# Expert layer: PSUM banks released at VectorE's read of them, and the experts summed by three additions of halves

## The diff under test

TensorE's wait ahead of a tile is no longer for `y_taken` (the addition to X of the tile two before) but for a count of `x_chain`: the eighth step of that tile's chain, the product of the two banks with `wsel`, the last read of its banks. For the first two tiles there is no wait. The sum over the 8 experts, one reduction over a strided view, is now three additions: 4 experts + 4 experts in place, 2 + 2 in place, and 1 + 1 into YB. The chain has 11 counts a tile instead of 9. Ahead of the recurrence one memset is split into two.

```diff
--- before.py
+++ after.py
@@ -390,7 +390,8 @@
             for c in range(NCH):
                 for t in range(TPC):
 
-                    pe.wait_ge(y_taken, c * TPC + t + 1)
+                    if c * TPC + t >= 2:
+                        pe.wait_ge(x_chain, (c * TPC + t - 2) * 11 + 8)
                     b0 = 3 * (t % 2)
                     for half in range(2):
                         nc.tensor.matmul(bank(b0 + half), ones16[:], bd16[:, half * CH:(half + 1) * CH], start=True, stop=False)
@@ -865,7 +866,7 @@
             with dve.Fori(0, NCH) as c:
                 for t in range(TPC):
                     b0 = 3 * (t % 2)
-                    link = Chain(dve, x_chain, (c * TPC + t) * 9)
+                    link = Chain(dve, x_chain, (c * TPC + t) * 11)
                     dve.wait_ge(y_ready, c * TPC + t + 1)
                     link.step(v.scalar_tensor_tensor(lg[:], bank(b0 + 2)[:, 0:NE], 1.0 / SCALE_W, bg[:], ALU.mult, ALU.add))
                     v.tensor_reduce(nmx[:], lg[:], AX.X, ALU.max, negate=True).then_inc(lg_ready, 1)
@@ -878,8 +879,11 @@
                     link.step(v.tensor_reduce(cm[:], cand[:], AX.X, ALU.max))
                     link.step(v.scalar_tensor_tensor(wsel[:], cand[:], cm[:], pr[:], ALU.is_equal, ALU.mult))
 
-                    link.step(v.tensor_tensor(YW, psum[:, b0:b0 + 2, :].rearrange("p b (e c) -> p (b e) c", c=P), wsel[:].unsqueeze(2).to_broadcast([P, NE, P]), ALU.mult))
-                    link.step(v.tensor_reduce(YB[:, 0, :], YW.rearrange("p e c -> p c e"), AX.X, ALU.add))
+                    link.step(v.tensor_tensor(YW, psum[:, b0:b0 + 2, :].rearrange("p b (e c) -> p (b e) c", c=P),
+                                              wsel[:].unsqueeze(2).to_broadcast([P, NE, P]), ALU.mult))
+                    link.step(v.tensor_tensor(YW[:, 0:4, :], YW[:, 0:4, :], YW[:, 4:8, :], ALU.add))
+                    link.step(v.tensor_tensor(YW[:, 0:2, :], YW[:, 0:2, :], YW[:, 2:4, :], ALU.add))
+                    link.step(v.tensor_tensor(YB[:, 0, :], YW[:, 0, :], YW[:, 1, :], ALU.add))
                     row = X[:, bass.ds(c * TPC + t, 1), :].rearrange("p o d -> p (o d)")
                     v.tensor_tensor(row, row, YB[:, 0, :], ALU.add).then_inc(y_taken, 1)
                     dve.wait_ge(y_taken, c * TPC + t + 3)
@@ -970,7 +974,7 @@
 
             layernorm(range(NT - TPC, NT))
 
-            for part, value in ((TZ[:, :, 1:2], ROUND_H), (TZ[:, :, 3:4], ROUND_H), (OZ[:, :, 1:2], -1.0), (OZ[:, :, 3:4], 1.0),
+            for part, value in ((TZ[:, :, 1:2], ROUND_H), (TZ[:, :, 3:4], ROUND_H), (OZ[:, 0, 1:2], -1.0), (OZ[:, 1, 1:2], -1.0), (OZ[:, :, 3:4], 1.0),
                                 (h_high[:, 0, 0:1], 0.0), (h_high[:, 1, 0:1], 0.0)):
                 chain.step(v.memset(part, value))
             v.memset(hc[:, 0:1], 0.0).then_inc(cell_ready, 1)
```

## What the kernel has to compute

```python
x = x + _L0_gnn_ref(_layernorm(x), adj, Wq, Wk)              # attention over a graph
x = x + _L0_ffn_ref(_layernorm(x)[None], W1, b1, Wg, bg, Wd, bd)[0]
x = x + _L1_gnn_ref(_layernorm(x), adj, W_fc, b_fc, w_att, b_att)
x = x + _L1_ffn_ref(_layernorm(x)[None], U_i, V_i, ...)[0]   # recurrence over 2048 steps

def _L0_ffn_ref(x, W1, b1, Wg, bg, Wd, bd):       # C = 128, HID = 512, E = 8
    xf = x.reshape(-1, C)
    H = jax.nn.gelu(xf @ W1 + b1, approximate=False)
    probs = jax.nn.softmax(H @ Wg + bg, axis=-1)
    assign = jnp.argmax(probs, axis=-1)
    out = jnp.zeros_like(xf)
    for e in range(8):
        y = H @ Wd[e] + bd[e]
        out = out + jnp.where((assign == e)[:, None], probs[:, e:e + 1] * y, 0.0)
    return out
```

## The kernel as it stood

| what | value |
|---|---|
| time, median of 3 runs | 2797.67 us (2795.16 to 2800.89) |
| the profiled execution's own time, and its span | 2799.04 us, 2797.0 us |
| mean granted TensorE clock over the span | 0.982 of full speed |
| busy share PE, DVE, ACT, POOL | 84%, 66%, 52%, 2% |
| expert layer, first product to last addition to X | 204.6 to 338.6 us of the span |
| granted clock in 204.7 to 239.8, 239.8 to 272, 272 to 305, 305 to 337 us | 0.89, 0.89, 0.90, 0.98 |
| fourth tile of chunks 0, 1, 2 on TensorE, first product to last | 7.8, 9.2, 9.1 us |
| stretch from 378 to 2760 us, granted clock | 1.00 |

### Its profile

The page is one execution under the profiler, slowest core; times in us unless marked ns, Lnnn a source line. Parts: engine busy times, 40 slices in busy tenths (PEclk is TensorE's granted clock), DMA queues, the critical chain, the costliest instruction groups (busy, mean ns, idle before and its releaser), DMA issues.

```text
span 2797.0 us, 80828 instructions
## 1 busy us (share of the span) xinstructions
PE 2337.2 (84%) x27238; PEld 1348.0 (48%) x27238; DVE 1848.7 (66%) x15056; ACT 1459.4 (52%) x8470; POOL 62.8 (2%) x54
## 2 busy tenths in 40 slices
PE   5989868888888888888888888888888888888887
PEld 4753356444444444444444444444444444444444
DVE  6575678666666666666666666666666666666666
ACT  5442235555555555555555555555555555555554
POOL 0021021000000000000000000000000000000000
PEclk8989889999999999999999999999999999999999
DMA  7010000000000000000000000000000000000000
GB/s 264 2 31 1 0 1 7 2 2 2 2 2 2 2 2 2 2 2 2 2 2 2 2 2 2 2 2 2 2 2 2 2 2 2 2 2 2 2 2 17
DMA packets 12744, 27.19 MB, mean 10 GB/s; under 512 B 1957, under 2 KB 9640, under 8 KB 10282
## 3 DMA queue, kind: packets, MB, share of 16 engines
q1 hardware_dynamic: 10266, 21.51, 2.2%
q10 hardware_dynamic: 2064, 0.55, 0.1%
HBM read 21.00 MB, written 1.05 MB: 8 GB/s over the span
## 4 chain that ended last, share of the span: by engine, by line
ACT 45%; PE 28%; DVE 15%; issue 10%; DMA 1%; SPq 0%; POOL 0%; DVEq 0%; ACTq 0%
ACT work L672 22%; ACT work L664 12%; PE psum L478 12%; DVE work L987 10%; ACT work L668 6%; ACT psum L666 4%; PE psum L502 3%; PE psum L344 3%; PE psum L406 2%; PE psum L500 2%; PE psum L460 2%; PE psum L357 2%; DVE work L908 1%; DMA work<-in_adj_dram 1%; DVE FT L946 1%
## 5 line engine op out<-in xcount | busy, mean ns | idle before, releaser
L460 PE MATMUL psum<-MASKT,identity_b 128*128 128x448 bf16 x6076 | 1478.6, 351 | 0.0
L500 PEld LDWEIGHTS psum<-work,MASK 128*128 128x128 f16 x6144 | 503.8, 96 | 852.2 <-issue 839.8
L664 ACT ACTIVATE work<-psum 128x1 f32<-128x1 f32 x2048 | 352.3, 172 | 1046.0 <-PE psum L502 1046.0
L672 ACT ACTIVATE work<-psum,work 128x3 f32<-128x3 f32 x2048 | 727.0, 355 | 0.0
L982 DVE TENSOR_SCALAR work<-work 128x1 f32<-128x1 f32 x2048 | 313.3, 153 | 546.0 <-ACT work L668 546.0
L502 PE MATMUL psum<-work,MASK 128*128 128x1 f16 x6144 | 641.9, 163 | 0.0
L500 PE MATMUL psum<-work,MASK 128*128 128x1 f16 x6144 | 641.9, 163 | 0.0
L478 PE MATMUL psum<-work,MASK 128*128 128x1 f16 x2048 | 333.8, 163 | 355.7 <-DVE work L987 353.9
L460 PEld LDWEIGHTS psum<-MASKT,identity_b 128*128 128x128 bf16 x6076 | 435.9, 96 | 184.6
L502 PEld LDWEIGHTS psum<-work,MASK 128*128 128x128 f16 x6144 | 502.6, 95 | 0.0
L498 PE MATMUL psum<-work,MASK 128*128 128x1 f16 x4096 | 488.4, 163 | 0.0
(11 more groups left out here) (153 smaller groups left out, 1350.2 us busy)
## 6 DMA issues: line engine op xcount, KB each, us to landing
work<-in_adj_dram SPq DMA_DIRECT2D x16, 1024.0 KB, 4.9
work<-in_L_ffn_Wd_dram SPq DMA_DIRECT2D x4, 512.0 KB, 6.8
out_dram<-work SPq DMA_DIRECT2D x4, 256.0 KB, 2.7
W<-in_L_ffn_W_dram ACTq DMA_DIRECT2D x1, 256.0 KB, 2.9
watt<-in_L_gnn_w_att_dram ACTq DMA_DIRECT2D x2, 64.0 KB, 6.0
work<-in_L_gnn_Wq_dram SPq DMA_DIRECT2D x1, 64.0 KB, 7.6
Wfc<-in_L_gnn_W_fc_dram ACTq DMA_DIRECT2D x1, 64.0 KB, 5.7
bfc<-in_L_gnn_b_fc_dram ACTq DMA_DIRECT2D x1, 64.0 KB, 5.8
```

The source lines that it names most:

```text
L460: nc.tensor.matmul(bank(b)[:, HALF:CH], identity_b[:], MASKT[:, part % NGATE, 0:CH - HALF], start=False, stop=False, skip_group_check=True)
L500: nc.tensor.matmul(into, Vparts[:, gate, 0, :], h_high[:, q, 0:1], start=False, stop=False, skip_group_check=True)
L664: nc.scalar.activation(sig_i[:, q], bank(NGATE * k)[:, col:col + 1], ACT.Sigmoid, scale=1.0 / SCALE_G).then_inc(i_ready, 1)
L672: nc.scalar.activation(TZ[:, t % 2, 0:5:2], bank(6 + t % 2)[:, 0:1].to_broadcast([P, 3]), ACT.Tanh, bias=hc[:, q], scale=sig_i[:, q]).then ...
```

## Expected

TensorE was taken to set the pace in the expert layer, about 135 of 2797 us, the only part affected. Idle time 7.0, clock 6 and sum 0.7 gave 13.7 us, so 2784 us, range 2775 to 2794.

## On the chip

New time over old: 0.9968, so close to no change.

The changed kernel takes 2789.25 us (median of 6 runs, 2786.80 to 2791.29), the kernel before beside it 2799.28. The ratio is 0.9968, 95% interval 0.9957 to 0.9980: about 9 us faster. The profiled execution's own time is 2791.29 us, its span 2789.2 us, its mean granted clock 0.985.

The account below looks back on a forecast made before the run.

Parts of the forecast that it names:

- The idle time: Expert layer, TensorE ahead of the fourth tile in three chunks: banks released at the read start it 2.34 us earlier, 7.0 us.
- The clock: Expert layer, fourth tiles after the wait: lower granted clock costs 7.7 us excess; most expected back, say 6 us.
- The sum: Expert layer, VectorE: the 1.88 us reduction becomes three additions, 1.45 us; saves 0.45 us a tile, 0.7 us behind the last.
- The way to the other side: Recurrence, 2048 steps: added instructions shift it, 10 ns more a step costs 20 us, giving 2804 us; chance of slower 0.06.
- a clock that still falls each time: Expert layer, fallback case: the clock gain does not come, 7.7 us are left and the time is 2790 us.

## Review

### Why the prediction held, and the part that it lacked

**The main cause.** TensorE's idle time ahead of the fourth tile of three chunks, 2.76 us each and now 0.42, is what the change removed, and with it the low clock behind it. With the early release alone, and the old reduction left in, the kernel took 2790.94 us against 2797.55, ratio 0.9975 (0.9966 to 0.9984), of the full change's 0.9968 (0.9957 to 0.9980). With the three additions alone it took 2792.77 us, ratio 0.9987 (0.9973 to 1.0000), which hardly tells it from no change.

**The idle time, forecast 3 x 2.34 = 7.0 us.** Right: the waits of 2.76, 2.75 and 2.76 us became 0.42 us each, and they are now ended by the read of the banks. What is left is the path through the next chunk's gelus and the softmax, which no release of banks shortens.

**The clock, forecast 6 us, at most 7.7.** The mechanism was right. When the wait was filled with 12 matmuls of no use, and the release left late, the fourth tiles took 6.15 us instead of up to 9.1, and the layer 127.5 us instead of 134.9. In the changed kernel's three traces the granted clock is 1.00 from the layer's second tile to TensorE's last. The Trainium skill, "TensorE: Matmul & The Clock Gate", section on the clock gate, says that the array runs at 1.2 or at 2.4 GHz and goes back to the lower one when idle; the traces agree, with a pair of 512-column matmuls in a fourth tile at 0.87 us at the lower level and 0.45 us at the higher. But the size was read from one trace, in which the clock had fallen behind all three waits. The excess of its three fourth tiles, counted from first product to first product, is 1.64 + 2.96 + 2.87 = 7.5 us, not 7.7. In a second trace of the same kernel the clock fell behind two of three, and the layer took 130.0 us: 3.3 us lost. So the term was mis-sized as a mean over executions: two traces give 7.5 and 3.3 us, and the kernel with the filled waits had a ratio of 0.9993 (0.9982 to 1.0003), at most 5 us, where 6 were forecast. How large the mean is stays open between these numbers. The Trainium skill, "TensorE: Matmul & The Clock Gate", in the same section, calls the chip's watch free-running and the number of slow matmuls at a kernel's start different from run to run. These traces show a difference from execution to execution behind a wait in mid-kernel, two falls of three against three of three.

**The sum, forecast 0.45 us a tile and 0.7 us on the path.** The three additions took 0.69, 0.42 and 0.29 us, 1.47 us with the gaps, against an estimate of 1.45; a tile of VectorE in the last chunk went from 6.15 to 5.71 us. The Trainium skill, "VectorE: DVE Perf Modes", section on the TRN2 errata, gives (N + 151) / 0.96 ns for an fp32 addition of N columns: 691, 424 and 291 ns, and the trace has medians of 691, 425 and 292. Counted behind the idle time and the clock, little is left for it: the layer's difference between the first trace of each kernel, 15.7 us, less 7.0 of idle time, 7.5 of clock and about 0.8 of a first tile that ran longer at the low clock before, leaves 0.4 us, and the second trace of before against the third of the changed kernel leaves 10.8 - 7.0 - 3.3 = 0.5 us. But without the cheaper sum the 7.0 us of idle time would not all have come through. With the early release and the old reduction the layer took 122.6 us, 3.4 more than in the changed kernel: VectorE, at 6.10 to 6.13 us a tile as slow as TensorE's 6.12, stayed behind, and from TensorE's start of the last tile to the layer's end it took 14.5 us against 12.0. The forecast put the sum off TensorE's path and added the terms as if each stood by itself; given the early release the sum was worth 3.4 us in the layer. In the whole kernel the two are only 2790.94 and 2789.68 us apart, as the changed kernel lost more in the next graph layer.

**What the forecast lacked.** It had no term for the second graph layer, where no instruction changes. From the last addition to X to the recurrence the changed kernel took 132.7, 130.8 and 132.7 us in three traces; five traces without the full change (the kernel before twice, the release alone, the sum alone, the filled wait) took 128.4 to 129.4. There 2 to 4 us are given back. In two stretches of 10.4 us at the same work TensorE's granted clock was 0.67 and 0.67 in two traces of the changed kernel (0.84 and 0.67 in the remaining one), where the kernel before had 0.84 and 1.00. The second trace of before against the third of the changed kernel closes the account: -0.7 us ahead of the layer, -10.8 in it, +4.1 between it and the recurrence, 0.0 in the recurrence, in all 2795.1 - 2787.7 = 7.4 us. Why the clock is lower there stays open: TensorE's idle gaps ahead of the first such stretch are the same in the traces (1.08 and 1.71 us), and no run was made that changes it. Whether it hangs on the moment at which the layer is reached is not shown either; the changed kernel reaches it earliest of all, at 323.9 to 326.7 us against 328.2 and more. That it belongs to the full change rests on three traces against five, not on an edit.

**The way to the other side, a recurrence shifted by the added instructions.** It did not occur: from its first memset to the end it took 2329.7 to 2329.8 us in all eight traces.

**The number.** The forecast of 13.7 us stood against a measured 9 to 10. It was near the layer's own gain (10.8 to 17.6 us, by the pair of traces), and missed what the next layer took back. The 2789.25 us lie beside the 2790 us that the prediction gave for a clock that still falls each time, and that is a coincidence: in the changed kernel's traces it fell behind none of these waits, and the time is that high because the next layer gave 2 to 4 us back and, as far as the two traces of the kernel before and the filled waits tell, because the clock was worth less than forecast in the mean.

### What to carry to other kernels

Release a buffer at its last read, not at the end of the chain of work behind it, where the producer's wait for it sets the pace; look for the one tile of a cycle that waits, as the mean over all tiles hides it. Look whether the consumer can follow the producer once it is let go: with the early release and the old reduction the layer stayed 3.4 us longer than with the cheaper sum. Ask what the producer's idle time costs it afterwards as well as during it, but don't size that from one trace: a clock that falls in some executions alone is worth its mean. And when a stage gets shorter, compare the untouched stages behind it too.

### What the runs showed of the hardware

- The clock does not fall behind the same idle time of TensorE each time. In the expert layer it fell behind 2.75 to 2.76 us in 5 of 6 cases, behind 2.35 to 2.37 us in 1 of 3, behind 0.42 to 0.56 us in none of 12, behind the filled waits in none of 3.
- The length of the wait does not decide it alone. In the second graph layer the clock was low behind waits of 1.08 and 1.71 us in the second chunk in all eight traces (in one of them only behind the 0.79 us that follow), and behind the same waits in the third chunk in all three traces of the changed kernel and in none of the other five.
- The kernel before went from 2792.7 to 2806.1 us over 29 runs, with mean granted clocks from 0.982 to 0.987, and the kernels with the early release from 2786.5 to 2792.4 us. The longest runs go with a low mean clock: the runs of the kernel before above 2802 us had mean clocks of 0.982 or 0.983, and with the three additions alone the three runs above 2800 us had 0.981 to 0.983. But with the waits filled the times still went from 2790.8 to 2802.2 us, though no run had a mean clock under 0.985. So the clock does not explain the whole spread, and the rest stays open.
- The instructions of an untouched layer can be granted another clock in one kernel than in another: 0.67 in both stretches of 10.4 us in two traces of the changed kernel (0.84 and 0.67 in the remaining trace, the stretch to the recurrence 130.8 us long), 0.84 and 1.00 before, with a cost of 2 to 4 us.
